# Channel attention on a centred Gram matrix with 32x32 score blocks, and the first image's queries copied in two sets

### What does this kernel compute?

```python
x_norm = _layer_norm_lastdim(xt)                      # per pixel, over 256 channels
qkv = jnp.einsum('bnc,oc->bno', x_norm, qkv_w) + qkv_b
q, k, v = (qkv[:, :, 0], qkv[:, :, 1], qkv[:, :, 2])  # each b, n, 8 heads, 32
attn = jnp.einsum('bnhi,bnhj->bhij', q, k) * scale    # 32x32 scores per head
attn = jnp.clip(attn, -50.0, 50.0)
attn = jax.nn.softmax(attn, axis=-1)
attn = jnp.where(jnp.isnan(attn), 1.0 / hd, attn)
out = jnp.einsum('bhij,bnhj->bhin', attn, v)
out = out.reshape(b, c, n)
out = jnp.einsum('oc,bcn->bon', proj_w, out) + proj_b[None, :, None]
...
x = x + _L0_conv_ref(_gn(x), ...)   # F and A below: attention over pixels
x = x + _L1_conv_ref(_gn(x), ...)   # C and B: gated scan
x = x + _L2_conv_ref(_gn(x), ...)   # D: attention over channels
x = x + _L3_conv_ref(_gn(x), ...)   # M, L and W: max pools of seven sizes
```

### What does the change do?

In stage D the normalised pixels are stored less one, and the query and key weights lose, in every row, the mean over channels together with the bias's share (`centred_weights`, once, before the first image). The ones column, the row of sums and all products with one row go. The second Gram tile is computed for its own 128 columns only; its other half is the transpose of a block of the first. The scores are computed as eight 32x32 blocks, written side by side in 64 columns, and the product with the output weights is done by 32x32 diagonal tiles without a block-diagonal copy. Some short VectorE instructions of stage D and of the pool coefficients are merged. At the head, the downsampling product comes before the folds, VectorE no longer waits for a fill by GpSimd before its first step, and the first image's queries are copied in two sets: heads 0 to 3 before the keys, heads 4 to 7 after them. Loads of later images have their own place in the sync engine's order. The order strings and bank lists of all engines are new.

```diff
 BANKS_S = """
-1 2 3 - -
+2 4 2 - -
 """
 BANKS_F = """
...
 SP_ORDER = """
-F4 A3 F4 A3 F4 A3 F3 A3 M6
+F5 X1 A3 X1 F3 A3 X1 F3 A3 F3 A2 M1 A1 M5
 """
 
...
-        SQX = sb("SQX", [P, QT * (C + 1)])
-        SQ = SQX[:, 0:CC * N].rearrange("p (c n) -> p c n", c=CC)
+        SQX = sb("SQX", [P, QT * C])
+        SQ = SQX[:, :].rearrange("p (c n) -> p c n", c=CC)
         XNT = SQX[:, :].rearrange("p (t c) -> p t c", t=QT)
         VAR = PS[:, 2, :]
...
                 sp.wait_ge(*pe_a.at(b - 1, "st3_1_3"))
-                sp.wait_ge(*act_f.at(b, "qh1_0"))
-                for j in range(4):
-                    for quad in (0, 2):
-                        copy(QST, quad, j, QH)
-                yield
-                sp.wait_ge(*dve_f.at(b, "ql1_0"))
-                for j in range(4):
-                    copy(QST, 1, j, QL)
-                yield
+                if b:
+                    sp.wait_ge(*act_f.at(b, "qh1_0"))
+                    for j in range(4):
+                        for quad in (0, 2):
+                            copy(QST, quad, j, QH)
+                    yield
+                    sp.wait_ge(*dve_f.at(b, "ql1_0"))
+                    for j in range(4):
+                        copy(QST, 1, j, QL)
+                    yield
+                else:
+                    yield from first_queries(0, ("qh0_1", "ql0_1"), stacked)
...
+                if b == 0:
+                    yield from first_queries(1, ("qh1_0", "ql1_0"), high_stacked)
+
+            def first_queries(m, ready, landed):
+
+                def copy(quad, j, src):
+                    sp.dma_start(QST[32 * quad:32 * quad + 32, 4 * m + j, :], src[32 * j:32 * j + 32, m, :]).then_inc(landed[j], 16)
+
+                sp.wait_ge(*act_f.at(0, ready[0]))
+                for j in range(4):
+                    for quad in (0, 2):
+                        copy(quad, j, QH)
+                yield
+                sp.wait_ge(*dve_f.at(0, ready[1]))
+                for j in range(4):
+                    copy(1, j, QL)
+                yield
 
             def max_rows(b, g):
 
...
-            interleave("SP", {"F": images(stream_f), "A": images(stream_a), "M": images(store)}, SP_ORDER)
+            interleave("SP", {"F": images(stream_f), "X": images(load, 1), "A": images(stream_a), "M": images(store)}, SP_ORDER)
...
-                e.wait_ge(*dve_d.at(b, "pb3"))
+                e.wait_ge(*dve_d.at(b, "pbi"))
                 for t in range(QT):
-                    e.activation(XNT[:, t, 0:C], bank("D", b, f"xnT{t // 2}")[:, C * (t % 2):C * (t % 2) + C], ACT.Identity,
+                    e.activation(XNT[:, t, :], bank("D", b, f"xnT{t // 2}")[:, C * (t % 2):C * (t % 2) + C], ACT.Identity,
...
-
+            def setup_keys():
...
-            def ones_column(b):
-
-                e.wait_ge(*pe_b.at(b, "sums2_1"))
-                e.memset(XNT[:, :, C:C + 1], 1.0).then_inc(*dve_d.step("xnt_ones"))
-                yield
...
-                e.scalar_tensor_tensor(out=PBI[:, :], in0=PMS[:, :], scalar=-0.5, in1=PVR[:, :], op0=ALU.mult, op1=ALU.mult)\
-                 .then_inc(*dve_d.step("pb3"))
+                e.tensor_tensor(PBI[:, :], PMS[:, :], PVR[:, :], ALU.mult).then_inc(*dve_d.step("pb3"))
+                e.wait_ge(*dve_d.at(b, "pb3"))
+                e.tensor_scalar(PBI[:, :], PBI[:, :], -0.5, -1.0, ALU.mult, ALU.add).then_inc(*dve_d.step("pbi"))
...
             def channel_softmax(b):
-                e.wait_ge(*pe_d.at(b, "rows"))
-                e.tensor_copy(SROW, bank("D", b, "rows")[0:1, 0:2 * C]).then_inc(*dve_d.step("srow"))
-                yield
                 e.wait_ge(*pe_d.at(b, "A"))
-                S = bank("D", b, "A")[:, 0:CC * P].rearrange("p (c j) -> p c j", c=CC)
-                for j in range(4):
-                    blk = slice(HD * j, HD * j + HD)
-
-                    e.tensor_scalar(AB[blk, :, :], S[blk, :, blk], SCALE, 50.0, ALU.mult, ALU.min).then_inc(*dve_d.step(f"ab{j}"))
-                    yield
-                    e.tensor_copy(AOK[blk, :, :], S[blk, :, blk]).then_inc(*dve_d.step(f"aok{j}"))
-                    yield
-                e.wait_ge(*dve_d.at(b, "aok3"))
+                S = bank("D", b, "A")[:, 0:CC * HD].rearrange("p (c j) -> p c j", c=CC)
+                e.tensor_scalar(AB[:, :, :], S, SCALE, 50.0, ALU.mult, ALU.min).then_inc(*dve_d.step("ab"))
+                yield
+                e.tensor_copy(AOK[:, :, :], S).then_inc(*dve_d.step("aok"))
+                yield
+                e.wait_ge(*dve_d.at(b, "aok"))
                 e.tensor_scalar(AB[:, :, :], AB[:, :, :], -50.0, None, ALU.max).then_inc(*dve_d.step("aclip"))
-                yield
...
+                e.wait_ge(*dve_d.at(b, "arow"))
+                e.tensor_scalar(AFL[:, :], ANN[:, :], -1.0 / HD, 1.0 / HD, ALU.mult, ALU.add).then_inc(*dve_d.step("afill"))
+                yield
                 e.wait_ge(*act_d.at(b, "aexp1"))
                 e.reciprocal(ASUM[:, :], ASUM[:, :]).then_inc(*dve_d.step("arec"))
                 yield
                 e.wait_ge(*dve_d.at(b, "arec"))
-
                 e.tensor_tensor(ASUM[:, :], ASUM[:, :], ANN[:, :], ALU.mult).then_inc(*dve_d.step("arok"))
                 yield
-                e.tensor_scalar(ANN[:, :], ANN[:, :], -1.0 / HD, 1.0 / HD, ALU.mult, ALU.add).then_inc(*dve_d.step("afill"))
-                yield
-                e.wait_ge(*dve_d.at(b, "afill"))
-                for cc in range(CC):
-                    e.tensor_scalar(AP_[:, cc, :], AEX[:, cc, :], ASUM[:, cc:cc + 1], ANN[:, cc:cc + 1], ALU.mult, ALU.add)\
+                e.wait_ge(*dve_d.at(b, "arok"))
+                for cc in range(CC):
+                    e.tensor_scalar(AP_[:, cc, :], AEX[:, cc, :], ASUM[:, cc:cc + 1], AFL[:, cc:cc + 1], ALU.mult, ALU.add)\
                      .then_inc(*dve_d.step(f"ap{cc}"))
-                    yield
-                e.wait_ge(*dve_d.at(b, "ap1"))
-                for j in range(4):
-                    blk = slice(HD * j, HD * j + HD)
-                    e.tensor_copy(ABD[blk, :, blk], AP_[blk, :, :]).then_inc(*dve_d.step(f"abd{j}"))
                     yield
...
-                    e.tensor_scalar(CGE[:, cc, :], KIDX[:, :], SC[:, cc:cc + 1], None, ALU.is_le).then_inc(*dve.step(f"cge{cc}"))
-                e.wait_ge(*dve.at(b, "cge1"))
+                e.tensor_tensor(CGE[:, :, :], KIDX[:, :].unsqueeze(1).broadcast_to([P, CC, KPOOL + 1]),
...
+                e.wait_ge(*pe_cen.at(0, "centre"))
+                for n, (w, label) in enumerate(((W2Q, "w2q"), (W2K, "w2k"))):
+                    off = bank("N", 0, "centre")[:, n * C:(n + 1) * C].unsqueeze(1).broadcast_to([P, CC, C])
+                    e.tensor_tensor(w[:, :, :], w[:, :, :], off, ALU.subtract).then_inc(*dve_cen.step(label))
...
-            e.wait_ge(*pool_set.at(0, "hb"))
...
+            def centred_weights():
+
+                s = take("N", 0, "centre", dve_cen, "w2k")
+                e.wait_ge(late_loaded, 16 * LATE_N)
+                for n, w in enumerate((W2Q, W2K)):
+                    at = slice(n * C, (n + 1) * C)
+                    for cc in range(CC):
+                        e.matmul(s[:, at], mat("mean256"), w[:, cc, :], start=(cc == 0), stop=False)
+                    mm = e.matmul(s[:, at], mat("mean256")[64:65, :], ROWS[:, at], start=False, stop=True)
+                mm.then_inc(*pe_cen.step("centre"))
+                yield
...
-                    e.wait_ge(*dve_d.at(b, "xnt_ones"))
                     for t in range(QT):
-                        mm = e.matmul(s[:, 0:C + 1], XNT[:, t, m * P:(m + 1) * P], XNT[:, t, :],
+                        mm = e.matmul(s[:, m * P:C], XNT[:, t, m * P:(m + 1) * P], XNT[:, t, m * P:C],
                                       start=(t == 0), stop=(t == QT - 1))
                     mm.then_inc(*pe_d.step(f"gram{m}"))
                     yield
+                e.wait_ge(*dve_d.at(b, "gram0"))
+                e.transpose(bank("D", b, "gram1")[:, 0:P], GRAM[:, 0, P:C], mat("ident")).then_inc(*pe_d.step("gramT"))
+                yield
 
             def channel_scores(b):
 
-                s = take("D", b, "rows", dve_d, "srow")
+                s = take("D", b, "T1", act_d, "t1")
                 e.wait_ge(*dve_d.at(b, "gram1"))
-                for cc in range(CC):
-                    e.matmul(s[0:1, cc * P:(cc + 1) * P], GRAM[:, cc, C:C + 1], mat("ident"), start=True, stop=True)
-                for cc in range(CC):
-                    e.matmul(s[0:1, C:2 * C], GRAM[:, cc, C:C + 1], W2Q[:, cc, :], start=(cc == 0), stop=False)
-                e.matmul(s[0:1, C:2 * C], ROWS[:, 2 * C:2 * C + 1], ROWS[:, 0:C], start=False, stop=True)\
-                 .then_inc(*pe_d.step("rows"))
-                yield
-
-                s = take("D", b, "T1", act_d, "t1")
-                e.wait_ge(*dve_d.at(b, "srow"))
+                e.wait_ge(*dve_cen.at(0, "w2k"))
                 for m in range(CC):
```

(72 more changed lines are left out.)

112 lines of the change are left out of this document (49 added, 63 removed), and 6 rows, old and new, of the table BANKS_B.

### Where does the old version spend its time?

How to read it: one execution, slowest core, us unless ns; L and a number is a source line. 1 busy time by engine, 2 the same in 40 slices (tenths; PEclk the granted TensorE clock), 3 DMA queues, 4 the chain that set the end, 5 groups by cost and what they waited for, 6 DMA issues and landing times.

```text
span 766.9 us, 9383 instructions
## 1 busy us (share of the span) xinstructions
PE 661.2 (86%) x3384; PEld 315.2 (41%) x3384; DVE 556.1 (73%) x1057; ACT 419.2 (55%) x703; POOL 35.7 (5%) x27
## 2 busy tenths in 40 slices
PE   4947998898999989999999897999579769799777
PEld 3633533343233354443534543343225324455332
DVE  3366347624646586854999798987898997998597
ACT  0304454759588488556776765575649565322321
POOL 3300000100002000000020000000210000000000
PEclk9967998899999999999999799999769969899979
DMA  7350123001000240001002200003000001000101
GB/s 263 97 151 2 56 48 111 2 1 56 1 1 0 48 112 2 2 1 56 0 1 48 56 2 2 1 1 110 1 1 1 0 1 56 0 1 0 56 1 55
DMA packets 15663, 26.87 MB, mean 35 GB/s; under 512 B 3409, under 2 KB 7153, under 8 KB 15490
## 3 DMA queue, kind: packets, MB, share of 16 engines
q1 hardware_dynamic: 12320, 22.80, 9.8%
q10 hardware_dynamic: 3298, 3.48, 1.6%
HBM read 14.09 MB, written 4.19 MB: 24 GB/s over the span
## 4 chain that ended last, share of the span: by engine, by line
PE 56%; DVE 19%; ACT 14%; issue 3%; DMA 3%; SPq 3%; ACTq 1%; DVEq 0%
PE PSB L1654 8%; PE PSB L1782 7%; PE PSB L1763 7%; PE PSB L1688 4%; PE PSB L1796 4%; PE PSB L1885 4%; PE PSB L1828 3%; PE PSB L1728 3%; ACT PT L631 3%; PE PSB L1748 3%; SPq L485 2%; DVE NEGMAX L1160 2%; DVE HB L1490 2%; PE PSB L1675 2%; PE PSB L2053 2%
## 5 line engine op out<-in xcount | busy, mean ns | idle before, releaser
L1160 DVE TENSOR_REDUCE NEGMAX<-PSB 128x2 f32<-128x512 f32 x128 | 80.4, 680 | 45.6 <-PE PSB L1728 45.5
L631 ACT ACTIVATE PT<-PSB 128x512 f32<-128x512 f32 x128 | 67.9, 604 | 64.8 <-PE PSB L1748 64.3
L1782 PE MATMUL PSB<-XNP,WTAP 64*64 64x512 f32 x576 | 64.5, 599 | 1.9 <-DVE XR L1203 1.9
L1728 PE MATMUL PSB<-KST,QST 96*128 96x256 f16 x256 | 44.1, 324 | 10.0 <-DMA KST<-KL 6.9
L1748 PE MATMUL PSB<-QST,KST 98*128 98x512 f16 x128 | 39.5, 413 | 10.2 <-DMA QST<-ML 7.2
L963 POOL TENSOR_TENSOR GA<-GA,PT 128x1024 f32<-128x1024 f32 x8 | 20.1, 2525 | 503.2 <-ACT PT L659 503.2
L1728 PEld LDWEIGHTS PSB<-KST,QST 96*128 96x128 f16 x256 | 26.7, 114 | 32.8 <-DMA KST<-KL 8.5
L1495 DVE TENSOR_TENSOR PA_<-HB 128x1024 f32<-128x1024 f32 x32 | 39.2, 1225 | 0.7
L1763 PE MATMUL PSB<-PT,VT 128*32 128x512 f32 x256 | 34.5, 610 | 5.9 <-ACT PT L631 4.6
L1782 PEld LDWEIGHTS PSB<-XNP,WTAP 64*64 64x64 f32 x576 | 22.2, 135 | 41.9 <-issue 41.8
L695 ACT ACTIVATE U<-PSB 64x512 f32<-64x512 f32 x32 | 26.6, 831 | 22.6 <-PE PSB L1782 22.0
(11 more groups left out here) (299 smaller groups left out, 1349.3 us busy)
## 6 DMA issues: line engine op xcount, KB each, us to landing
XF<-in_x SPq DMA_DIRECT2D x8, 512.0 KB, 3.8
QST<-QH SPq DMA_DIRECT2D x32, 128.0 KB, 2.4
XR<-in_x SPq DMA_DIRECT2D x4, 1024.0 KB, 5.0
QST<-QL SPq DMA_DIRECT2D x16, 128.0 KB, 3.0
out<-ACC SPq DMA_DIRECT2D x2, 1024.0 KB, 6.2
out<-ACC SPq DMA_DIRECT2D x8, 256.0 KB, 2.1
PS<-in_cw ACTq DMA_DIRECT2D x1, 1152.0 KB
WDS<-in_wds SPq DMA_DIRECT2D x1, 1024.0 KB, 7.1
```

The costliest lines, as they stand in the source:

```text
L631: e.activation(PROB[:, 4 * kt + j, :], bank("A", b, f"st{g}_{kt}_{j}")[:, :], ACT.Exp)\
L1160: e.tensor_reduce(NEGMAX[:, h, 2 * j:2 * j + 2], bank("A", b, f"s{h}_{j}")[:, :].rearrange("p (t k) -> p t k", t=2), AX.X, ALU.max, negate ...
L1728: mm = e.matmul(s[:, t * NK:(t + 1) * NK], QST[0:96, h, qt * P:(qt + 1) * P], KST[0:96, h, :], start=True, stop=True)
L1782: mm = e.matmul(banks[gi][64 * half:64 * half + 64, :], WTAP[rows, cc, tap(2 * cc + gi, dy, dx), :], XNP[rows, cc, dy + 16 * half:dy + 16 ...
```

### How fast was the old version?

| | before |
|---|---|
| time, median of 3 runs (lowest to highest) | 767.22 us (766.24 to 768.68) |
| the profiled execution: its own time, its span | 768.66 us, 766.9 us |
| PE busy | 661.2 us, 86% |
| DVE busy | 556.1 us, 73% |
| ACT busy | 419.2 us, 55% |
| granted TensorE clock, mean | 0.931 |
| PE's share of the chain that ended last | 56% |
| DVE's share of that chain | 19% |

### Did it help?

Faster: a run takes 3.2% less time than it did.

| | before | after |
|---|---|---|
| time, median of 4 runs (lowest to highest) | 767.25 us (766.24 to 768.68) | 743.37 us (739.93 to 745.86) |
| ratio to before, 95% interval | 1 | 0.9684 [0.9641, 0.9728] |
| span of the profiled execution | 766.9 us | 740.5 us |
| PE busy | 661.2 us | 634.9 us |
| DVE busy | 556.1 us | 545.4 us |

A forecast was written before the change was run, and what follows sets the result against it. TensorE was taken to bound the kernel, busy 661.2 of 766.9 us, with VectorE a close second from the middle on. 767 less 8 for the head and 13 for stage D gave 746 us, range 738 to 757.

The forecast's parts named there:

- 8 us for the head: Head: earlier downsampling, some 2 us, and an earlier key copy, about 7 us, together 8 us, all on the chain.
- 13 for stage D: Stage D: 4 us per image, 16 for four, less 3 for centring; all 13 us taken since both bounding engines are relieved.
- stage D's products shrink by 4 us per image: Stage D, per image: 5.5 us less TensorE work, less charges of 1 and 0.5 us; VectorE some 3 us less.
- The Gram product: Stage D, per image: 7.20 us for 32 instructions; half of them shrink to half the columns, 1.8 us less.
- the row of sums: Stage D, per image: it goes, 0.86 us for its query part and about as much again for the rest.
- T1: Stage D, per image: its one-row products go, 1.4 us less TensorE work.
- A was to lose 0.8 us of bias rows: Stage D, per image: the one-row products in A go, about 0.8 us less TensorE work.
- 1.5 us were charged against the gain: Stage D, per image: 1 us charged for many more 32x32 instructions, since 64 such narrow ones took 2.0 us, and 0.5 for the transpose.
- Centring the weights: Done once: costs 3 us, set against stage D's 16 us for four images.
- The wait for GpSimd's fill: Head: VectorE's statistics waited 6.30 us, last for the fill of HB; without that wait downsampling starts some 2 us earlier.
- The queries in two sets: Head: with four heads' queries sent first, the key copy that the first scores await lands about 7 us sooner.
- The way to slower: Small diagonal products do not overlap, new orders make TensorE wait mid-kernel; 4 us per image lost, 775 us; chance of slower 0.02.

### Why was the prediction right, and where its steps were not?

The forecast of 746 us was 2.6 us off and the direction right. The mechanism behind it, less work for a TensorE that bounds the kernel, is the right one. That the number came out so close is in good part luck: its two terms, 8 us for the head and 13 for stage D, were too large as gains in time, and it had no term for the new orders, which are worth as much as stage D's change by itself. The two errors nearly cancelled.

- **Forecast: TensorE is the bound, and stage D's products shrink by 4 us per image.** The mechanism holds; the size was too small. In the last image the Gram product, the row of sums, T1 and A took 14.19 us of TensorE before and 7.51 after, 6.7 us less. The Gram product (2.0 less; 1.8 forecast), the row of sums (1.9; 1.7) and T1 (1.4; 1.4) were sized well. A and the transpose were not. A was to lose 0.8 us of bias rows, and 1.5 us were charged against the gain: 1 us for the many small instructions of A and of the output product, 0.5 us for the transpose. In fact A's 32 instructions of 32 columns took 0.44 us where the two wide blocks with their bias rows took 1.92; the sixteen diagonal ones of the output product took 1.07 us where the old four took 1.13; the transpose took 0.11. The forecast's own entries add up to 5.7 us and not to the 5.5 it states, which changes nothing. Centring the weights, charged at 3 us, took TensorE 3.4 us and VectorE 1.3 once; what it costs in time was not measured by itself.
- **Forecast: stage D brings 13 us, and all of it reaches the end because both busy engines are relieved.** With stage D's change alone, under the old orders, the kernel became 1.4% faster, 10.7 us (ratio 0.9861, interval 0.9827 to 0.9894), although TensorE was busy 17.6 us less. Near enough as a number, but the reason is not borne out: an order written for longer steps left part of the saved time as waits. TensorE's idle time rose from 105.7 to 113.4 us.
- **Forecast: the head gives 8 us, all on the chain.** The first scores came 8.6 us sooner in the changed kernel, near the forecast, but out of two terms that were both off. The wait for GpSimd's fill was to give 2 us and gave 4.4: with it put back the scores came at 43.22 us in place of 38.86. It could do so only because the folds had also been moved; they ended at 15.5 us before, whatever VectorE did. The queries in two sets were to give 7 us and gave about 4.2: in one set the scores came at 45.38 us, against 41.22 in a profile of the changed kernel whose key product ran at the same lower clock. The end did not follow by as much, and this is the step that failed. With the head's changes alone on the kernel before, the scores came 7.4 us sooner and the time fell by 0.6%, 4.6 us. In the changed kernel the queries in one set cost 0.2% to 0.35% and the wait for the fill 0.1% to 0.3%, neither clear of the spread. There the lead is smaller already at the first image's convolution in the gated scan: 4.4 us against the kernel before in one profile, 0.9 in another.
- **The orders were taken as neutral, except as a danger.** They were not, and this is the main thing the sum lacked. With every part of the change in place but the old orders and banks, the kernel took 755.8 us (ratio 0.9824, interval 0.9787 to 0.9860); with the new ones 743.4 (0.9684, 0.9641 to 0.9728). About 11 of the 24 us come only with the orders. One place of them was shown: spreading the last image's ten softmax steps between four of the max pools' steps, as the old order does, cost 4 to 5 us (0.9735 against 0.9684 and 0.9670), by a 2.98 us wait of TensorE and products at the lower clock behind it. For the rest there are traces and no experiment: between 400 and 560 us the new orders get 145.2 us of work out of VectorE where the old get 134.4, and the last image's convolution starts 15.9 us sooner (548.4 and 564.3). Which places of the strings do that stays open, and so does how much of it is only the closing up of places that the change left empty, and how much is the banks.
- **The way to slower, that the small diagonal products do not overlap and that TensorE waits in the dense middle, did not occur.** The sixteen diagonal products took 1.07 us, no more than the four they replace. With the products of A in another order, in which four neighbouring instructions and not two write the same rows of PSUM, the kernel took 742.1 us, the same.

The main cause of the outcome is therefore less work on TensorE in stage D (10.7 us by itself) together with orders fitted to it (about 11 us more). Once they are fitted, each piece counts: with 3.15 us of one-row products per image put back (and a short copy by VectorE) the time rose from about 742 to 755.8 us, about as much as the 12.6 us of work; with the scores wide and the block-diagonal copy back it rose to 756.8. These prices do not add up to the whole gain, since each was measured under orders that were fitted to the kernel without the piece.

### What carries over to other kernels?

Where engines run a fixed interleaving, a change of durations and a change of the order are two terms: price them apart, and run the new parts under the old order once before believing either. Look for chains of short dependent steps that lead back to the bounding engine and keep them together in the other engines' orders; four 1.2 us steps between them cost 4 to 5 us here. A saving at the head counts by how far the end moves, not by how much sooner the first big product starts. And profile the same kernel twice before pricing a few microseconds from one profile: here the first scores of two profiles of one kernel lay 2.4 us apart, because one product fell into the lower clock in one of them.

### What did the runs show of the hardware?

Products of 32 columns by 32 output rows were far cheaper than expected: 32 instructions in 0.44 us, 14 ns for each, with two or with four neighbours on the same group of 32 rows about alike (0.46 and 0.49 us in the timelines). The Trainium skill's page "TensorE: Matmul & The Clock Gate" ("Wait — 56ns, not 53.3ns?") says that the distance from start to start never falls below about 25 ns however few columns there are. These products go to four separate groups of 32 output rows, a case that the sentence does not speak of, and for them the trace shows 14 ns; the measurement decides. Sixteen 32x32 diagonal products of 256 columns took 1.07 us, about the same as four on the whole array, though they write one bank; the page "TensorEngine Tiling (Array Packing)" of the Trainium skill, Key Properties, says that different tiles can execute in parallel, and with this the trace agrees.

A wait can cost TensorE more than its length: behind an idle stretch of 2.98 us the clock stood at the lower level, 0.50, and a product took 1.93 us instead of 1.07. The length of the wait right before a product does not settle it, though. At the head the key product took 3.65 us at a granted clock of 0.53 in one profile of the changed kernel, behind 2.10 us of idle time, and 1.97 us at 1.00 in another, behind 1.42; in the kernel before with the new head alone it took 1.97 us behind 2.66 us, and with the wait for the fill back behind 3.15 us. These are the rows of the two profiles of the changed kernel:

```profile
33.28 3.65 PE L1719 MATMUL PSB<-XDS,WK 128*128 128x256 f32 x8 [2.10 <-DVE XDS L1136]
```

```profile
32.62 1.97 PE L1719 MATMUL PSB<-XDS,WK 128*128 128x256 f32 x8 [1.42 <-DVE XDS L1136]
```

VectorE and GpSimd got in each other's way here: in the changed kernel VectorE's scaling of the first 256 columns of the key weights took 1.06 us while GpSimd multiplied its filter taps up to 28.5 us, and the next ones 0.34 us each once GpSimd was done:

```profile
21.65 6.85 POOL L976 TENSOR_TENSOR WTAP<-PS 64x384 f32<-64x384 f32 x8 [14.00 <-DMA PS<-in_cw]
...
27.60 1.06 DVE L1023 TENSOR_SCALAR WK<-WK,COL 128x256 f32<-128x256 f32 x1
...
28.84 0.34 DVE L1023 TENSOR_SCALAR WK<-WK,COL 128x256 f32<-128x256 f32 x1
```

In the second profile GpSimd worked up to 29.4 us, and two scalings were slow, 0.93 and 1.15 us. The Trainium skill's page "GPSIMD Engine Reference" (Specifications) names this contention for SBUF with VectorE's two-input and two-port instructions; that the scaling, which reads one tile, runs as a two-port instruction is not shown by any trace here.
